# Attention scores as four 32-row fp32 tiles in place of a stacked fp32r operand filled by DMA

## The chip, the cores and the metric

The kernel runs on one core of a Trainium2 chip. Its time is that of the device, in microseconds, and the median of the runs counts. Names: PE is TensorE, ACT ScalarE, DVE VectorE, POOL GpSimd, SP SyncE (it only issues DMAs here). fp32r is a second way to read fp32 operands, issued as one matmul; a matmul of plain fp32 is issued as two instructions.

## What is computed

The reference is one transformer block with adaptive layer norm on x of 2 x 1024 x 128 in fp32. Cut to what matters here:

```
h = layernorm(x) * (1 + ca) + sa
q, k, v = split(h @ c_attn_w.T + c_attn_b)               # 16 heads of 8 channels
q_lat, k_lat, v_lat = q @ q2l_w.T + q2l_b, k @ kv2l_w.T + kv2l_b, v @ kv2l_w.T + kv2l_b   # 32 latents
q_lat, k_lat = rope(q_lat), rope(k_lat)
att = softmax(causal((q_lat @ wqk_w.T + wqk_b) @ k_lat.T * 32**-0.5))
x = x + ga * ((att @ v_lat) @ l2o_w.T + l2o_b) @ cproj_w.T ...
x = x + gb * (layernorm, then the top 512 tokens of each batch through a 128-512-128 GELU block)
```

## The kernel before

Four heads make a unit, so there are 8 units (u = 0 to 7), 4 for each batch. A unit has two halves of 512 queries (the later half first) and 12 chunks of 128 keys: 8 for the later half, 4 for the earlier. The causal mask cuts the chunks to 512, 512, 512, 512, 512, 384, 256, 128 and 512, 384, 256, 128 query columns. All engines run the same written order, `STEPS`, made by `plan` from assumed costs; the units are pipelined: while unit t has its scores, softmax and values, unit t+1 has its row maxima and unit t+2 its projections.

The way of one unit: `hT` (normalised x, transposed) is projected to q and k (L990), split into high and low parts (L413, L713) and written to DRAM (`q8_scratch`, L341). For each unit SP loads 96 rows back (`load_s8`, L333). Eight fp32r matmuls map them to latents, plain and rotated (`project`, L1061); ACT evicts them (L448), POOL makes the rope (`rotate`, L591 and L593), and q goes through `wqk` (L1067). Queries and keys are split again into high and low parts, `parts` (ACT L456 and L464, DVE L780, POOL L600). `load_half` then copies them by twelve DMAs a unit into `stack` (L353): for each head 96 rows, query high, low, high against key high, high, low, so that one fp32r matmul over 96 rows gives a product of nearly fp32 precision.

`max_scores` (L1083, with a bf16 mask matmul on diagonal blocks, L1086) makes scores into one of the banks 4, 5, 7 only for DVE's row maxima (`row_max`, L788). The negated maxima, split in two parts, are transposed (`turn`, L1095), copied (L480), and loaded by four small DMAs for each half into rows 96 and 97 of `stack` (`load_rows`, L363), against rows of ones. `scores` (L1107) then makes scores less maximum in one fp32r matmul over 128 rows for each head, ACT takes the exponential of two heads at a time (L472, 192 instructions), POOL zeroes the diagonal's upper part (L634), and `values` (L1121) multiplies by v in four column tiles of 32, one for each head, in plain fp32, two chunks later:

```python
for n in range(2):
    j = 2 * pair + n
    ins = mm(E[pair][:, n, 0:w], st[:, 1, j, 128 * k:128 * k + 128],
             st[:, 0, j, 512 * q + off:512 * q + 512], start=True, stop=True)
...
for j in range(G):
    ins = mm(O[32 * j:32 * j + 32, off:512], vu[t % 2][:, k, j, :], probs[:, c % RING, j, 0:w],
             start=(k == 0), stop=(c in LAST), skip_group_check=True)
```

A bank of 4, 5, 7 is given out in turn, and PE waits until its last content was read (`bank_free`). The work after attention (`LATE` in the last two units, then `TAIL`) is done for quarters of 512 tokens: output map, x1, second norm, router scores, `compare` (DVE, 30 instructions for each batch) and `rank` (PE), and the block of two matmuls, f1 (L1171) and f2 (L1180). The quarters of the first batch have f1 and f2 inside unit 7, those of the second in the tail.

## Time and profile before

| | us |
|---|---|
| median of 3 runs (527.69 to 528.9) | 528.49 |
| profiled execution, its span | 527.0 |
| first exponential starts | 97.9 |
| unit 0, units 1 to 5, unit 6, unit 7 (exponentials of 24 each) | 49.0, 241.1, 52.9, 43.3 |
| last exponential to the end | 42.8 |
| mean granted clock of TensorE, share of 2.4 GHz | 0.873 |

The span runs from the first to the last instruction of the profiled execution. A matmul's record has its true start, but its end is modelled and reaches past the next start, so paces are read from start to start. A wait names the engine and line that came last.

### The profile page before, as it was taken

How to read it: one execution, taken by the hardware profiler on the slowest of the kernel's cores; microseconds unless marked ns; L12 is line 12 of the kernel's file. 1: busy time of each engine (PE TensorE's matmuls, PEld its weight loads, DVE VectorE, ACT ScalarE, POOL GpSimd, SP SyncE). 2: the span in 40 equal slices, each digit the busy share in tenths (PEclk: the TensorE clock that was granted, in tenths of full speed). 3: DMA queues.
4: the chain of work that ended last, by engine and by line, in shares of the span. 5: the costliest groups of instructions: out<-in, count | busy, mean ns of one | idle time of the engine just before them, and what ended most of it. 6: DMA issues, size and time to landing. Idle time of an engine off the chain costs nothing.

```text
span 527.0 us, 6950 instructions
## 1 busy us (share of the span) xinstructions
PE 413.2 (78%) x2354; PEld 242.6 (46%) x2354; DVE 309.4 (59%) x671; ACT 269.0 (51%) x398; POOL 196.9 (37%) x184
## 2 busy tenths in 40 slices
PE   0872688389959986995999599969959978988695
PEld 0640445254535544452555345444525554455545
DVE  5684388257726853782577168537825683620767
ACT  2353134346536672664565366736634477754260
POOL 8000255224635564467246355434610100013720
PEclk9995558669978996998799799979998998999688
DMA  9089972990595279129815952791099000000011
GB/s 282 36 262 219 156 121 61 124 119 20 92 130 64 61 96 124 22 71 128 106 25 90 124 64 62 96 124 23 3 133 109 0 2 2 1 1 0 2 41 42
DMA packets 22915, 42.64 MB, mean 81 GB/s; under 512 B 2368, under 2 KB 7136, under 8 KB 22720
## 3 DMA queue, kind: packets, MB, share of 16 engines
q1 hardware_dynamic: 22288, 40.78, 49.4%
q10 hardware_dynamic: 592, 1.41, 0.8%
q8 instruction: 20, 0.33, 0.3%
q14 instruction: 15, 0.12, 0.1%
HBM read 9.68 MB, written 5.24 MB: 28 GB/s over the span
## 4 chain that ended last, share of the span: by engine, by line
PE 49%; DMA 24%; DVE 10%; SPq 8%; ACT 4%; issue 4%; DVEq 0%; ACTq 0%
DMA stack<-parts 22%; PE ps L1083 12%; PE ps L1121 10%; PE ps L1107 9%; SPq L353 5%; DVE pm L788 4%; SPq L363 3%; PE ps L1180 3%; PE ps L1171 3%; PE ps L1067 2%; DMA xs<-in_x 2%; PE ps L1086 1%; PE ps L1061 1%; ACT probs L472 1%; PE ps L990 1%
## 5 line engine op out<-in xcount | busy, mean ns | idle before, releaser
L788 DVE TENSOR_REDUCE pm<-ps 128x1 f32<-128x512 f32 (+3 forms) x304 | 193.1, 659 | 140.0 <-PE ps L1086 116.4
L472 ACT ACTIVATE probs<-ps 128x1024 f32<-128x1024 f32 (+1 forms) x192 | 152.1, 811 | 129.3 <-PE ps L1107 129.0
L1083 PE MATMUL ps<-stack 96*128 96x512 f32 (+3 forms) x384 | 147.9, 436 | 64.0 <-DMA stack<-parts 57.3
L1083 PEld LDWEIGHTS ps<-stack 96*128 96x128 f32 x384 | 79.3, 223 | 129.4 <-issue 69.0
L591 POOL TENSOR_TENSOR rope<-rope,tables 128x512 f32<-128x512 f32 x56 | 71.0, 1275 | 145.8 <-ACT rope L448 145.8
L1107 PE MATMUL ps<-stack 128*128 128x512 f32 (+3 forms) x384 | 121.8, 404 | 2.2 <-ACT probs L472 1.8
L634 POOL TENSOR_SCALAR_AFFINE_SELECT probs<-probs 128x512 f32<-128x512 f32 x64 | 40.7, 636 | 152.5 <-ACT probs L472 152.5
L1121 PE MATMUL ps<-probs,vu 128*32 128x512 f32 (+3 forms) x768 | 82.9, 505 | 5.0 <-ACT oc L487 5.0
L1107 PEld LDWEIGHTS ps<-stack 128*128 128x128 f32 x384 | 71.0, 205 | 17.8 <-issue 8.4
L448 ACT ACTIVATE rope<-ps,consts 128x512 f32<-128x512 f32 x64 | 43.4, 686 | 36.1 <-PE ps L1061 35.7
L1086 PE MATMUL ps<-maskb,identb 128*128 128x128 bf16 (+2 forms) x176 | 51.2, 291 | 0.0
L593 POOL TENSOR_TENSOR rope<-rope 128x512 f32<-128x512 f32 x28 | 35.6, 1272 | 2.2
L1061 PE MATMUL ps<-s,wsplit 96*128 96x512 f32 x64 | 33.8, 543 | 2.1 <-DMA s<-q_scratch 1.4
L1086 PEld LDWEIGHTS ps<-maskb,identb 128*128 128x128 bf16 x176 | 19.2, 109 | 26.7 <-issue 20.6
L1121 PEld LDWEIGHTS ps<-probs,vu 128*32 128x32 f32 x768 | 15.7, 109 | 23.2 <-issue 10.5
L1067 PE MATMUL ps<-rope,weights 128*128 128x512 f32 x32 | 20.2, 716 | 5.5 <-DVE rope L916 5.5
L780 DVE SCALAR_TENSOR_TENSOR parts<-ps,bqk,parts 128x512 fp32r<-128x512 f32 x16 | 12.0, 750 | 14.4 <-ACT parts L456 14.3
L1061 PEld LDWEIGHTS ps<-s,wsplit 96*128 96x128 f32 x64 | 15.2, 239 | 9.0 <-issue 6.4
L600 POOL TENSOR_TENSOR parts<-rope,parts 128x512 fp32r<-128x512 f32 x14 | 17.9, 1279 | 2.0 <-ACT parts L464 2.0
L456 ACT ACTIVATE parts<-ps,bqk 128x512 fp32r<-128x512 f32 x16 | 11.0, 686 | 11.2 <-PE ps L1067 10.7
L1171 PE MATMUL ps<-late,weights 128*128 128x512 f32 x32 | 15.7, 636 | 0.4 <-ACT parts L521 0.4
L823 DVE RECIPROCAL recd<-ps 128x16 f32<-128x16 f32 x16 | 4.0, 250 | 20.1 <-PE ps L1130 20.1
(134 smaller groups left out, 368.3 us busy)
## 6 DMA issues: line engine op xcount, KB each, us to landing
stack<-parts SPq DMA_DIRECT2D x96, 256.0 KB, 10.2
s<-q_scratch SPq DMA_DIRECT2D x21, 256.0 KB, 4.5
q_scratch<-stack SPq DMA_DIRECT2D x2, 2048.0 KB, 9.8
xs<-in_x SPq DMA_DIRECT2D x4, 256.0 KB, 8.3
tables<-in_tables SPq DMA_DIRECT2D x1, 1024.0 KB, 10.6
stack<-stack SPq DMA_DIRECT2D x1, 1024.0 KB, 16.8
stack<-nmT SPq DMA_DIRECT2D x64, 4.0 KB
out_x<-late SPq DMA_DIRECT2D x4, 256.0 KB, 2.3
```

The lines of the kernel that those rows point to most:

```text
L448: nc.scalar.activation(rope[:, rot, rope_at(u, a, half)], ps[:, prep_bank(u, "proj", n), :], ACT.Identity, bias=bias).then_inc(proj_ev, 1)
L472: nc.scalar.activation(probs[:, c % RING, 2 * pair:2 * pair + 2, 0:w], E[pair][:, :, 0:w], ACT.Exp).then_inc(exp_done, 1)
L591: nc.gpsimd.tensor_tensor(r, r, table[:, n:n + 512], ALU.mult).then_inc(rope_step, 1)
L593: nc.gpsimd.tensor_tensor(rope[:, 0, n:n + 512], rope[:, 0, n:n + 512], rope[:, 1, n:n + 512], ALU.add).then_inc(rope_done, 1)
L634: nc.gpsimd.affine_select(out=p, in_=p, compare_op=ALU.is_ge, fill=0.0, base=0, pattern=[[0, G], [1, 128]], channel_multiplier=-1).then_in ...
L788: nc.vector.tensor_reduce(pm[v % 2][:, i // 4, i % 4, j:j + heads, part], ps[:, work(t, "max", m), 0:heads * w].rearrange("p (j n) -> p j ...
L1061: mm(bank_free("proj", n, u, bank=prep_bank(u, "proj", n)), wsplit[:, 2 * a + rot, :], s8[:, a, 512 * half:512 * half + 512], start=True, ...
L1083: ins = mm(bank[:, j, :], st[0:SR, 0, j0 + j, 128 * i:128 * i + 128], st[0:SR, 1, j0 + j, k0:k0 + w], start=True, stop=not diagonal, skip_ ...
L1086: ins = mm(bank[:, :, w - 128:w], identb[:], maskb[:].rearrange("p (o n) -> p o n", o=1).to_broadcast([128, heads, 128]), start=False, sto ...
L1107: ins = mm(E[pair][:, n, 0:w], st[:, 1, j, 128 * k:128 * k + 128], st[:, 0, j, 512 * q + off:512 * q + 512], start=True, stop=True)
L1121: ins = mm(O[32 * j:32 * j + 32, off:512], vu[t % 2][:, k, j, :], probs[:, c % RING, j, 0:w], start=(k == 0), stop=(c in LAST), skip_group ...
L1171: mm(bank_free("f1", k, f, bank=F1_BANK[k][f]), w1[:, 128 * f:128 * f + 128], h2T[:, n5], start=True, stop=True).then_inc(f1_mm, 1)
```

## The change

The kernel is written anew around the scores. `load_s8`, `load_half`, `load_rows`, the scratch in DRAM, `parts`, `stack` and both splits are gone; SP and ACT issue only the loads of the inputs and the stores of the output. The weights of q and k are multiplied with the latent maps once (`fold`, into `wf`, two matmuls for each of four groups), and `project` maps `hT` to latents directly, in plain fp32 over 128 rows. The latents of a unit lie head by head in 32 rows each; the ropes' results and `queries` are used as they are (`side`, in `qk`), so scores and maxima are plain fp32 matmuls over the 32 rows of one head. In a step the scores of two heads (rows 0 to 63 or 64 to 127) are issued beside the max scores of the other two; maxima of narrow blocks are no longer put together in one bank. The shift by the maximum is a second, accumulating fp32r matmul of each head over 32 rows (`shifts`), whose operand POOL makes from the transposed maxima (`spread`). The mask stays a bf16 matmul over 128 rows, one for each head.

Order: unit 0 starts with its earlier half, so only 6 of the 96 ranges of row maxima (128 queries of four heads against up to 512 keys) come before the first scores; the first 12 steps then have 18 ranges, 14 projections and 4 query maps, where a later step has one range. In a later unit, the two slots of a step have projections at its steps 0, 2, 4, 6 (two each) and the query map in the first slot of 3 and 9. The second batch's transposes and v go into unit 1, the gates into unit 1, their rows into unit 3; f1 and f2 of all four quarters go into the tail, after `compare` of the second batch; `rank` of the first batch comes at the end of the third step after its `compare`. The three banks 4, 5, 7 are still given out in turn; in the tail all but bank 6.

```diff
...
+def ranges_at(n):
+    if n < 4:
+        return ((6,), (7, 8), (9, 10), (11,))[n]
+    if n < 12:
+        return tuple(r for r in range(14, 24) if 4 + (r - 14) * 8 // 10 == n)
+    return (n + 12,) if n + 12 < NR else ()
...
+def step(n):
+    out, (first, second) = [], jobs_at(n)
+    mine = ranges_at(n)
+    for pair, jobs in ((0, first), (1, second)):
+        beside = [("max", (r, 1 - pair)) for r in mine[:1]]
+        out += [("scores", (n, pair))] + beside + [("shift", (n, pair))]
+        out += [("mask", x) for _, x in beside if diagonal(x[0])] + jobs
+        if not pair and n >= LAG:
+            out.append(("values", n - LAG))
+    for r in mine[1:]:
+        out += with_masks([("max", (r, 1)), ("max", (r, 0))])
+    if n == 3:
+        out += with_masks([("max", (12, 1)), ("max", (12, 0))]) + [("turn", 1)]
+        out += with_masks([("max", (13, 1)), ("max", (13, 0))])
+    out += [("turn", p) for p in range(2, NP) if turn_at(p) == n]
...
+for tasks, banks in ((FIRST + PRE, (0, 1, 2, 3, 4, 5, 7)), ([x for s in STEPS for x in s], (4, 5, 7)),
+                     (TAIL, (4, 5, 7, 0, 1, 2, 3))):
+    for n, task in enumerate(banked(tasks)):
+        BANK[task] = banks[n % len(banks)]
...
-            def load_half(u, half):
-                n, ph = slice(512 * half, 512 * half + 512), HALVES.index(half)
-                for done in (qH_done, qL_done, kH_done, kL_done):
-                    sp.wait_ge(done, 2 * u + ph + 1)
-                if u >= 2:
-                    sp.wait_ge(score_mm, 2 * (NC * (u - 2) + LAST[ph] + 1))
-                for a, rows in ((0, (0, 1, 0)), (1, (2, 2, 3))):
-                    for s, part in enumerate(rows):
-                        sp.dma_start(stack[u % 2][s * 32:(s + 1) * 32, a, :, n].bitcast(F32),
-                                     parts[:, part, n].bitcast(F32)).then_inc(half_in[half], 16)
...
+            def spread(p):
+                u, h = PHASES[p]
+                pool.wait_ge(nmT_done, p + 1)
+                if u >= 2:
+                    pool.wait_ge(score_mm, 2 * LAST[PHASE[u - 2, h]] + 2)
+                nc.gpsimd.tensor_tensor(shift[:, u % 2, h, :].rearrange("p (i n) -> p i n", i=4),
+                                        nmT[:, p % 2].rearrange("p (o n) -> p o n", o=1).to_broadcast([128, 4, 128]),
+                                        shm.rearrange("p (i o) -> p i o", o=1).to_broadcast([128, 4, 128]),
+                                        ALU.mult).then_inc(shift_done, 1)
...
+            def fold(g):
+                rows, bank = slice(32 * g, 32 * g + 32), bank_free("wf", g)
+                pe.wait_ge(wp_in, 16)
+                for a, w in ((0, wq), (1, wk)):
+                    ins = mm(bank[:, 256 * a:256 * a + 256], w[rows, :],
+                             wlat[rows, 2 * a:2 * a + 2, :].rearrange("p k m -> p (k m)"), start=True, stop=True)
+                ins.then_inc(wf_mm, 1)
...
+            def project(x):
+                u, a, h, rot = x
+                b, g = u // NG, u % NG
+                bank = bank_free("proj", x)
+                pe.wait_ge(wf_done, g + 1)
+                pe.wait_ge(hT_done, 2 * b + h + 1)
+                n, kind = T * b + 512 * h, 2 * a + rot
+                mm(bank, wf[:, g, 128 * kind:128 * kind + 128], hT[:, n:n + 512], start=True,
+                   stop=True).then_inc(proj_mm, 1)
...
+            def max_scores(r, pair):
+                p, i, part = RANGES[r]
...
+                q, k = qk[:, u % 3, 0, 128 * i:128 * i + 128], qk[:, u % 3, 1, 512 * part:512 * part + w]
+                for j in (2 * pair, 2 * pair + 1):
+                    rows = slice(32 * j, 32 * j + 32)
+                    ins = mm(bank_free("max", (r, j))[:, 0:w], q[rows], k[rows], start=True, stop=not diagonal(r),
+                             skip_group_check=True)
+                    if not diagonal(r):
+                        ins.then_inc(max_mm, 1)
+            def mask(r, pair):
+                w = width(r)
+                for j in (2 * pair, 2 * pair + 1):
+                    mm(bank_of("max", (r, j))[:, w - 128:w], identb[:], maskb[:], start=False, stop=True,
+                       skip_group_check=True).then_inc(max_mm, 1)
...
+            def scores(n, pair):
+                p, k, off = CHUNKS[n]
+                u, h = PHASES[p]
+                for j in (2 * pair, 2 * pair + 1):
+                    rows = slice(32 * j, 32 * j + 32)
+                    emptied(j)
+                    holds[j] = ("scores", (n, pair))
+                    mm(ps[:, j, 0:512 - off], qk[rows, u % 3, 1, 128 * k:128 * k + 128],
+                       qk[rows, u % 3, 0, 512 * h + off:512 * h + 512], start=True, stop=False, skip_group_check=True)
+            def shifts(n, pair):
+                p, k, off = CHUNKS[n]
+                u, h = PHASES[p]
+                pe.wait_ge(shift_done, p + 1)
+                for j in (2 * pair, 2 * pair + 1):
+                    rows = slice(32 * j, 32 * j + 32)
+                    ins = mm(ps[:, j, 0:512 - off], onesr[rows, :], shift[rows, u % 2, h, off:512], start=False,
+                             stop=True, skip_group_check=True)
+                ins.then_inc(score_mm, 1)
...
-            def max_scores(t, m):
...
-                    ins = mm(bank[:, j, :], st[0:SR, 0, j0 + j, 128 * i:128 * i + 128], st[0:SR, 1, j0 + j, k0:k0 + w],
-                             start=True, stop=not diagonal, skip_group_check=True)
...
-            def scores(t, c, pair):
-                _, q, k, off, w = CHUNKS[c]
-                st = stack[t % 2]
-                if NC * t + c >= 1:
-                    pe.wait_ge(exp_done, 2 * NC * t + 2 * (c - 1) + pair + 1)
-                for n in range(2):
-                    j = 2 * pair + n
-                    ins = mm(E[pair][:, n, 0:w], st[:, 1, j, 128 * k:128 * k + 128],
-                             st[:, 0, j, 512 * q + off:512 * q + 512], start=True, stop=True)
-                ins.then_inc(score_mm, 1)
...
```

## Rows read from the trace of the kernel before

**Rows 1.** The page: busy time by engine, and the chain that ended last.

```profile
PE 413.2 (78%) x2354; PEld 242.6 (46%) x2354; DVE 309.4 (59%) x671; ACT 269.0 (51%) x398; POOL 196.9 (37%) x184
...
PE 49%; DMA 24%; DVE 10%; SPq 8%; ACT 4%; issue 4%; DVEq 0%; ACTq 0%
```

**Rows 2.** Busy time by stage, us: stretch, its length, engines (instructions), TensorE clock, DMA.

```profile
0.00:97.90 97.90, 57.30 (x189) 35.52 (x190) 64.90 (x168) 34.47 (x61) 28.37 (x20) 0.77 0.71 160
97.90:146.90 49.00, 39.81 (x217) 22.92 (x216) 28.33 (x49) 27.01 (x39) 22.71 (x22) 0.84 0.63 86
146.90:388.00 241.10, 204.73 (x1181) 116.50 (x1182) 143.02 (x255) 137.38 (x200) 120.47 (x114) 0.91 0.59 80
388.00:440.90 52.90, 41.61 (x250) 24.29 (x249) 32.09 (x77) 26.87 (x36) 5.09 (x8) 0.90 0.37 45
440.90:484.20 43.30, 38.86 (x250) 21.95 (x253) 12.82 (x37) 29.11 (x41) 4.46 (x7) 1.00 0.01 1
484.20:527.00 42.80, 30.92 (x276) 21.43 (x268) 28.27 (x85) 14.14 (x22) 15.82 (x13) 0.79 0.09 26
```

**Rows 3.** The waits: who waited for whom, us in total, times, longest.

```profile
PE ps L1083 <- DMA stack<-parts: 57.3, 13, 10.6
...
PE ps L1083 <- DVE pm L788: 5.1, 11, 2.2
```

**Rows 4.** The chain that ended last in order of time: start us, us, what.

```profile
52.97 19.62 DMA stack<-parts
...
261.25 0.99 PE ps L1121 x8
...
509.11 3.63 PE ps L1171 x8
512.74 7.14 PE ps L1180 x64
```

**Rows 5.** The timeline of TensorE, 263.4 to 266.7 us: start, us, instructions, idle before.

```profile
263.50 0.50 PE L1083 MATMUL ps<-stack 96*128 96x512 f32 x1 [0.47 <-DVE pm L788]
...
264.30 0.40 PE L1083 MATMUL ps<-stack 96*128 96x512 f32 x1
264.54 0.39 PE L1061 MATMUL ps<-s,wsplit 96*128 96x512 f32 x1
...
265.24 0.40 PE L1083 MATMUL ps<-stack 96*128 96x512 f32 x1
265.57 1.06 PE L1121 MATMUL ps<-probs,vu 128*32 128x512 f32 x8
266.56 0.50 PE L1083 MATMUL ps<-stack 96*128 96x512 f32 x1
```

**Rows 6.** The timeline of all engines, 262.5 to 265 us.

```profile
262.51 0.23 PE L1086 MATMUL ps<-maskb,identb 128*128 128x128 bf16 x1
...
262.55 0.47 PE L1061 MATMUL ps<-s,wsplit 96*128 96x512 f32 x1
262.78 0.69 DVE L788 TENSOR_REDUCE pm<-ps 128x1 f32<-128x512 f32 x1 [0.20 <-PE ps L1086]
...
264.04 1.39 DVE L788 TENSOR_REDUCE pm<-ps 128x1 f32<-128x512 f32 x2 [0.37 <-PE ps L1083]
```

**Rows 7.** Groups by line and form: busy us, mean ns of one | idle before.

```profile
L591 POOL TENSOR_TENSOR rope<-rope,tables 128x512 f32<-128x512 f32 x56 | 71.0, 1275 | 145.8 <-ACT rope L448 145.8
...
L1121 PE MATMUL ps<-probs,vu 128*32 128x512 f32 x384 | 51.8, 611 | 5.0 <-ACT oc L487 5.0
...
L1121 PE MATMUL ps<-probs,vu 128*32 128x384 f32 x128 | 13.6, 498 | 0.0
...
L861 DVE SCALAR_TENSOR_TENSOR tables<-late,scol 128x128 bf16<-128x128 f32 x8 | 2.7, 344 | 0.0
...
L859 DVE TENSOR_SCALAR rope<-late,scol 128x896 bf16<-128x896 f32 x2 | 1.6, 811 | 0.1
```

**Rows 8.** The timeline of all engines, 10 to 26 us.

```profile
18.05 3.55 PE L990 MATMUL ps<-probs,extra 128*128 128x512 f32 x4 [0.53 <-ACT probs L421]
```

More of the change, by code:

```diff
@@ new lines, in with_masks @@
+def with_masks(tasks):
+    out = []
+    for kind, x in tasks:
+        out.append((kind, x))
+        if kind == "max" and diagonal(x[0]):
+            out.append(("mask", x))
+    return out
+def step(n):
[13 more added lines that the diff above has]
+    out += [("turn", p) for p in range(2, NP) if turn_at(p) == n]
+    out += [("norm", p) for p in range(NP - 1) if LAST[p] + LAG + 1 == n]
+    return out + ONCE.get(n, [])
@@ new lines, with banked @@
+PRE = with_masks(BEFORE)
+STEPS = [step(n) for n in range(NN)]
+FIRST = [("mod", 0), ("wf", 0), ("bias", 0), ("bias", 1), ("bias", 2), ("bias", 3), ("T", 0),
+         ("proj", (0, 0, 0, 0)), ("proj", (0, 0, 0, 1)), ("proj", (0, 1, 0, 0)), ("proj", (0, 1, 0, 1)),
+         ("T", 1), ("wf", 1), ("wqk", (0, 0)),
+         ("proj", (0, 0, 1, 0)), ("proj", (0, 0, 1, 1)), ("proj", (0, 1, 1, 0)), ("proj", (0, 1, 1, 1))]
+def banked(tasks):
+    out = []
+    for kind, x in tasks:
+        if kind == "max":
+            out += [(kind, (x[0], 2 * x[1] + n)) for n in range(2)]
+        elif kind == "f1":
+            out += [(kind, (x, f)) for f in range(FT)]
+        elif kind in ("proj", "wqk", "turn", "norm", "T", "v", "wf", "mod", "bias", "map", "rows", "yT", "x1", "zT",
+                      "router", "compare", "rank", "f2"):
+            out.append((kind, x))
+    return out
@@ L955, in _, with task @@
-            for kind, k in TAIL:
-                if kind == "norm":
-                    norm(NU - 1, 1)
-                else:
-                    late(kind, k)
+            def task(kind, x):
+                if kind == "max" and not diagonal(x[0]) or kind == "mask":
+                    row_max(*x)
+                elif kind == "norm":
+                    norm(x)
+                elif kind == "v":
+                    v_copy(x)
+                    if x == 1:
+                        load_values(0)
+                elif kind == "values" and x % 12 == 1 and x // 12 + 1 < NU:
+                    load_values(x // 12 + 1)
+                elif kind == "T":
+                    normalise_first(x)
+                elif kind == "gates":
+                    gates()
+                elif kind == "map":
+                    output_map(x)
+                elif kind in ("x1", "z", "compare", "rank", "f2", "fin"):
+                    late(kind, x)
@@ L970, in transposes @@
                 for n in range(4):
[L971 removed]
+                    ins = nc.tensor.transpose(bank[:, 128 * n:128 * n + 128], zn[:, 4 * i + n, :], ident)
                 ins.then_inc(zn_tr, 1)
[L974 to L979 removed]
```

1299 lines of the change are left out of this document (597 added, 702 removed).

## The prediction

> **What bounds the kernel now.** I read the page first. PE is busy 78% of the span and has 49% of the chain that ended last; DMA has another 24% of that chain and no other engine comes near [rows 1]. Next the stages [rows 2]: the first 97.9 us bring no exponential, unit 0 takes 49.0, units 1 to 5 241.1 (48.2 each), unit 6 52.9, unit 7 43.3, the tail 42.8. They add up to the profiled span of 527.0. The reader should see two kinds of loss there: the granted clock is 0.77 in the first stage and 0.91 in units 1 to 5, and DMA is busy 0.71 and 0.59. Then the waits: PE stood 57.3 us before L1083 for the copies into `stack`, up to 10.6 at a time [rows 3], about 7 a unit; in the first stage one such copy alone holds the chain for 19.62 [rows 4]. So the loop is bound by PE plus one DMA wait a unit, the start by DMA. The change takes every such DMA away and pays on PE.
>
> **Prices on PE.** At full clock, start to start, a 512-column fp32r matmul takes 0.24 (264.30 to 264.54) [rows 5]; I use 0.23, 0.18, 0.12, 0.11 for 512, 384, 256, 128 columns. Plain fp32 of 512 columns takes 3.63 for four, 0.9 each [rows 4]. Four column tiles of plain fp32 side by side take 0.99 to the next work, the time of one [rows 4]: 0.88 without the change of tiling behind them. By width, 51.8 us for 48 visits against 13.6 for 16 is 0.23 per 128 columns [rows 7], so 0.88, 0.66, 0.45, 0.24. No row shows four *row* tiles. They could be as free as column tiles (0.88) or wait for each other (4 x 0.88 = 3.5); I take 0.88, since the column tiles, issued in the same way, are the nearest row. A change of tiling costs 0.10 going in (265.24 to 265.57 against 0.23) and, going out, 0.11 plus a weight load that is no longer hidden, 0.50 against 0.40 [rows 5]. So 0.1 to 0.2; I take 0.15.
>
> **A steady unit, after.** Scores and maxima: 24 visits of four tiles, 12 at 512 columns and 4 at each other width, 12 x 0.88 + 4 x (0.66 + 0.45 + 0.24) = 16.0. Shifts: two heads side by side, 12 x 0.23 + 4 x 0.41 = 4.4. Values 8.0. Eight projections, now plain fp32, 8 x 0.9 = 7.2. Query maps 2 x 0.9 = 1.8. Masks 32 x 0.04 (262.51 to 262.55 [rows 6]) = 1.3, transposes 1.1. Sum 39.8. Before it was: 96 fp32r products 17.6, values 8.0, projections 8 x 0.23 = 1.9, maps 1.8, masks 0.9, transposes 1.1, sum 31.3. The splits on ACT, DVE and POOL that go away were not on the chain, so their removal is worth nothing; POOL's two `spread` of about 1.28 [rows 7] replace two subtractions of the same size. DVE gets 48 reductions a unit in place of 38, about 26 us instead of 24, and loses 1.5 of splitting; it has 53 to do it in. The memsets that go to POOL lie beside the loading of the inputs; if they did not, they would cost some 3.
>
> Changes of tiling: before, 2 for each `values`, 24 x 0.15 = 3.6. After, a step with diagonal masks or jobs goes row, full, column, row, full, row: 5 changes in ten steps, 2 to 3 in the other two, 55 in all, 8.2.
>
> A new wait: the three banks. A step hands out four banks in turn, two for each pair of heads, so the fourth tile of a step's first group needs the bank whose maximum was made in the group just before. A bank is back 0.2 (263.50 to 264.04, less 0.23 of columns and 0.1 of weights) + 0.69 (reduction) + 0.03 (263.47 to 263.50) = 0.92 after its matmul [rows 5, 6]; PE has only the shift, 0.23, to fill that. The wait of 0.7 stands ahead of the shift and `values`, since PE takes its instructions in order: behind the waiting tile stand the shift, the exponential on ACT that it releases, and two further groups; where a mask lies between, a little less. In the eight steps of a unit whose second slot has no job, about 0.6 each: 4.8. Elsewhere a projection covers most of it.
>
> Unit: 39.8 + 8.2 + 4.8 = 52.8; I take 53 against 48.2. The DMA wait and the half-clock time it brought are inside the 48.2, so this is already net of the gain.
>
> **The other stages.** *First scores.* The first quarter of `hT` is ready at about 17 (now 18.05, where L990 starts [rows 8]). Four projections, the first two at half clock (3.55 for two [rows 8]), take until 22; DVE turns q and k (three operations of 0.7 each) by 23.5; query map 0.9 and ACT 0.7: 25; four more projections: 28. Four ranges of maxima bound by DVE, 16 reductions of 0.69 and less, 36; then PE has a map, two projections, eight small value matmuls and a range before `turn`: 41; ACT 0.25, POOL 1.28 and hand-overs: 44. Bounds 40 to 50. So 54 us go at the start.
>
> *Unit 0.* 53 plus six more ranges, mostly without scores beside them (9), six projections (5.4), two maps (1.8), two folds (1), more changes of tiling (3): 73.
>
> *Units 1 to 5.* 5 x 53, plus 11 for what was in the first stage: transposes and values of the second batch and DVE's eleven dependent gate operations in unit 1 (7), the rows in unit 3 (4).
>
> *Unit 6.* No jobs: 53 - 9.0 - 1; the late work costs about 6 (today 52.9 against 48.2 in spite of lost jobs [rows 2]): 49.
>
> *Unit 7.* Scores without maxima beside them leave half the tiles empty, but a visit lasts as long: 16.0 + 4.4 + 8.0 + 24 x 0.15 = 32. Second norm's transposes, router, `compare`, `rank`: 7. `rank` follows after steps of 1.9, 1.2 and 3.4, while `compare` needs 16 x 0.34 + 14 of up to 0.81 [rows 7], about 12 on DVE; PE waits 5.5. Together 45.
>
> *Tail.* 42.8, plus f1 and f2 of the first batch, which were in unit 7: 2 x 3.63 + 7.14 [rows 4] = 14.4. The chain of norm and router runs ahead of f1 in PE's order, so it hides none of this: 57.
>
> **Sum.** 44 + 73 + 276 + 49 + 45 + 57 = 544. The median of the runs lies 1.5 above the profiled span, so 545.5.
>
> **A rule from the Trainium skill.** The rows show four column tiles in the time of one [rows 4, 5]. The Trainium skill, "TensorE: Matmul & The Clock Gate", section on packing small matmuls, gives a measured gain of 3.07 for four row tiles of 32 rows and 512 columns, not 4. By that figure a visit takes a third longer, a unit 4.8 more, and the sum would be about 584; no row here bears on row tiles.
>
> **Rivals.** (1) *Faster.* The price is one number, the steady unit, and it decides: 17 us over the seven units that have maxima is 2.4 each, so below about 50.6 the change wins. That happens if the ring of banks does not bind (the shift and masks run while the tile waits, and DVE is early): 53 - 4.8 = 48.2, and the sum is 544 - 7 x 4.8 = 510, 512 as a run. For it: PE waited only 5.1 in eleven times for L788 before [rows 3]. Against it: there, a bank was asked for every third matmul with scores between them; now two tiles at once. (2) *Row tiles do not run side by side.* Fully serial visits add 24 x 3 x 0.67 = 48 a unit, over 900 in all; tiles that hold each other up by a third of a visit add 24 x 0.22 = 5.3 a unit, 42 in all, 587. For it: only that no row shows row tiles; against it: the column tiles. The Trainium skill's figure of 3.07, above, lies near the second case. (3) *The clock.* It fell to 0.77 and 0.79 in the stages with idle PE [rows 2]. If PE, now without the DMA waits, stays below full clock as units 1 to 5 do at 0.91, the steady unit's array time grows by a tenth, about 4 a unit, to some 575.
>
> **How the numbers follow.** Forecast, slower with the unit near 53: 0.45. Row tiles mostly serial: 0.07. Row tiles a third held up, or the clock: 0.10. Faster by (1) or by cheaper changes of tiling: 0.34. Within 0.2% (what a measurement of this kernel can tell from no change): 0.04. So slower 0.62, same 0.04, faster 0.34. Range: below, 0.1 instead of 0.15 for 55 changes (2.8 a unit) together with half the bank wait (2.4) gives 544 - 7 x 5.2 + 1.5 = 509, and a start at 40 makes 505. Above, 0.2 for a change of tiling and the wait in all twelve steps add 2.8 + 2.4 a unit, 582, and a start at 50 makes 588; I go to 590. Left out: serial tiles and the far end of faster, about 2 in 10. The likeliest case's own range is 530 to 575.
>
> **What would show it.** The first exponential at 40 to 50 and no DMA between inputs and output; the granted clock near 1.0 from unit 0 on. 24 visits a unit with the first instructions of four row tiles starting within some tens of nanoseconds (serial tiles: 0.4 apart). PE waiting for `row_max` about 0.6 at the head of most steps. Units 1 to 5 at 53 each, unit 0 near 73, a tail near 57. Wrong if the steady unit is under 50, or if DVE or ACT turns out to hold the chain.

## The result, and the profile after

The changed kernel takes **600.58 us** (median of 4 runs, 596.18 to 602.74) where the kernel before takes 528.64 (4 runs beside them): ratio **1.133, 95% interval 1.129 to 1.137**. The prediction said slower, 545.5, with 505 to 590 as its range. The direction was right; the loss is 72 us where 17 were forecast, and the time lies outside the range. Here and below a ratio leaves out executions more than 1.5% above the quickest of their kernel, which medians do not, and none is given where only one is left. The profiled execution has a span of 596.9 us, and it is the one that the rows below show.

The page after (busy time by engine; three lines of the busy tenths in 40 slices; the chain that ended last, by engine):

```profile
PE 554.8 (93%) x3682; PEld 246.6 (41%) x3682; DVE 296.1 (50%) x714; ACT 255.6 (43%) x359; POOL 200.4 (34%) x202
...
PE   6999989999889999999989998999999999686895
...
PEclk9997768979899999999979997999999967956798
DMA  8000000000000000000000000000000000000002
...
PE 88%; DVE 8%; ACT 2%; issue 1%; DMA 1%; POOL 0%; DVEq 0%; ACTq 0%
```

Against [rows 1] the DMA has left the chain (24% before, 1% now), and PE has gone from 49% to 88% of it. So what the change set out to remove is gone. But PEclk falls to 6 and 7 tenths in slices in which the line above it shows PE busy for 9 tenths of the time.

The same stretches as in [rows 2], by stage after (start:end, length, busy us of PE, of its weight loads, of DVE, ACT and POOL, granted clock, DMA share, GB/s): up to the first exponential, units 0 to 7, the tail.

```profile
0.00:49.40 49.40, 41.84 (x176) 23.66 (x177) 27.96 (x99) 13.74 (x23) 14.99 (x20) 0.97 0.26 86
49.40:142.00 92.60, 90.58 (x467) 35.63 (x468) 40.57 (x85) 33.70 (x48) 33.30 (x31) 0.83 0.00 1
142.00:205.80 63.80, 58.17 (x429) 25.09 (x430) 34.98 (x87) 29.03 (x41) 22.11 (x22) 0.97 0.00 1
205.80:259.50 53.70, 53.70 (x399) 21.39 (x400) 28.89 (x60) 27.45 (x38) 25.49 (x28) 1.00 0.00 1
259.50:320.50 61.00, 59.45 (x407) 23.47 (x408) 30.27 (x62) 29.13 (x41) 25.63 (x24) 0.94 0.00 1
320.50:378.80 58.30, 56.77 (x399) 22.48 (x400) 30.40 (x60) 27.47 (x38) 25.63 (x24) 0.94 0.00 1
378.80:432.60 53.80, 53.80 (x402) 21.48 (x406) 28.75 (x60) 27.49 (x39) 22.11 (x22) 1.00 0.01 1
432.60:481.80 49.20, 48.59 (x413) 22.01 (x405) 31.26 (x83) 24.91 (x34) 7.12 (x10) 1.00 0.01 1
481.80:537.60 55.80, 47.52 (x317) 20.67 (x320) 17.57 (x43) 22.38 (x32) 15.81 (x14) 0.70 0.00 1
537.60:596.90 59.30, 44.36 (x288) 30.73 (x288) 25.44 (x84) 20.29 (x30) 8.23 (x7) 0.82 0.07 18
```

The reader should first look at units 2 and 5, the two with nothing but steady work: 53.7 and 53.8 us at a granted clock of 1.00, where the prediction's unit is 53. Then at the clock of the others. The clock has two levels, so the time at half clock is twice (1 - granted clock) x length, and where PE is busy in it, half of that is lost. The last two columns of this table are worked out so:

| stage | predicted | measured | (1 - clock) x length | rest |
|---|---|---|---|---|
| first exponential | 44 | 49.4 | 1.5 | 47.9 |
| unit 0 | 73 | 92.6 | 15.7 | 76.9 |
| units 1 to 5 | 276 | 290.6 | 9.1 | 281.5 |
| unit 6 | 49 | 49.2 | 0 | 49.2 |
| unit 7 | 45 | 55.8 | 16.7 | 39.1 |
| tail | 57 | 59.3 | 10.7 | 48.6 |
| sum | 544 | 596.9 | 53.7 | 543.2 |

The rest is the prediction's sum to within 1 us, but that is partly luck: errors in single stages cancel, and the predicted tail starts from 42.8 us at a clock of 0.79, so some 9 us of lost clock are in the 544 already. Of the miss of 53 us that leaves at most 45 for the clock (its column is an upper bound where PE stood idle at half clock, as for some of unit 7 and the tail) and 8 for work and waits. The experiments test whether the clock is the cause.

**What PE did before the clock fell.** The timeline of PE after, two groups of unit 7 with two row tiles each, at either level of the clock (start, us, instructions):

```profile
485.64 2.08 PE L1008 MATMUL ps<-qk 32*128 32x512 f32 x4
486.73 1.42 PE L1017 MATMUL ps<-shift,onesr 32*128 32x512 f32 x2
...
502.12 1.13 PE L1008 MATMUL ps<-qk 32*128 32x512 f32 x4
502.68 0.80 PE L1017 MATMUL ps<-shift,onesr 32*128 32x512 f32 x2
```

From the first scores to the shift it is 1.09 us at half clock and 0.56 at full. Unit 7 has scores without maxima beside them: two of four row tiles work, and PE counts as busy. In units 3 and 4 another thing stands ahead of the fall. The timeline of DVE, POOL and PE in unit 3:

```profile
299.00 0.19 DVE L694 TENSOR_REDUCE nm<-pm 128x16 f32<-128x32 f32 x1
299.07 1.26 POOL L519 TENSOR_TENSOR rq<-rp 128x512 f32<-128x512 f32 x1
299.23 1.14 DVE L697 CAST nmx<-nm 128x16 fp32r<-128x16 f32 x1
300.30 2.34 POOL L561 TENSOR_TENSOR xs<-xs,bc 128x1024 f32<-128x1024 f32 x1
300.40 2.27 DVE L699 TENSOR_TENSOR nmx<-nm,nmx 128x16 fp32r<-128x16 f32 x1
...
303.33 0.69 PE L984 MATMUL ps<-qk 32*128 32x512 f32 x1 [1.53 <-DVE pm L684]
...
319.71 0.20 DVE L697 CAST nmx<-nm 128x16 fp32r<-128x16 f32 x1
319.95 0.18 DVE L699 TENSOR_TENSOR nmx<-nm,nmx 128x16 fp32r<-128x16 f32 x1
```

DVE's two operations of 0.20 and 0.18 take 1.14 and 2.27 when they lie beside POOL's, and end with them. The next row maximum is late, the bank is not back, PE stands 1.53 us; 2.4 us after it goes on, at 305.69, the clock falls for 6.8 us.

### The profile page after: what moved, and what is told of

Its sections match the earlier page's. It is cut to its first block, busy times and chain, and to the rows that moved or that the text cites. A ratio compares the mean times of both kernels' runs of the same rounds, so it can differ in the third digit from the quotient of the medians.

```text
span 596.9 us, 9462 instructions
## 1 busy us (share of the span) xinstructions
PE 554.8 (93%) x3682; PEld 246.6 (41%) x3682; DVE 296.1 (50%) x714; ACT 255.6 (43%) x359; POOL 200.4 (34%) x202
## 4 chain that ended last, share of the span: by engine, by line
PE 88%; DVE 8%; ACT 2%; issue 1%; DMA 1%; POOL 0%; DVEq 0%; ACTq 0%
PE ps L1008 23%; PE ps L984 15%; PE ps L1033 12%; PE ps L961 11%; PE ps L992 5%; PE ps L1017 4%; PE ps L971 3%; PE ps L1069 3%; PE ps L1104 2%; DVE pm L684 2%; PE ps L1041 1%; PE ps L1092 1%; PE ps L926 1%; DVE nmx L699 1%; PE ps L935 1%
## 5 line engine op out<-in xcount | busy, mean ns | idle before, releaser
L984 PE MATMUL ps<-qk 32*128 32x512 f32 (+3 forms) x768 | 230.8, 560 | 6.5 <-DVE pm L684 6.4
L1008 PE MATMUL ps<-qk 32*128 32x512 f32 (+3 forms) x768 | 185.4, 565 | 1.2 <-ACT probs L404 1.0
L1017 PE MATMUL ps<-shift,onesr 32*128 32x512 f32 (+3 forms) x384 | 120.8, 623 | 0.0
L508 POOL TENSOR_TENSOR rp<-rp,tables 128x512 f32<-128x512 f32 x60 | 75.4, 1268 | 96.0 <-ACT rp L381 96.0
L984 PEld LDWEIGHTS ps<-qk 32*128 32x128 f32 x768 | 87.4, 191 | 42.7 <-DVE pm L684 26.9
L1008 PEld LDWEIGHTS ps<-qk 32*128 32x128 f32 x768 | 61.9, 194 | 92.1 <-ACT probs L404 46.5
L961 PE MATMUL ps<-hT,wf 128*128 128x512 f32 x128 | 74.2, 673 | 1.0 <-ACT hT L371 1.0
L381 ACT ACTIVATE rp<-ps,bl 128x512 f32<-128x512 f32 x60 | 41.2, 687 | 16.1 <-PE ps L961 14.0
L1017 PEld LDWEIGHTS ps<-shift,onesr 32*128 32x128 f32 x384 | 39.2, 198 | 16.9 <-issue 15.3
L992 PE MATMUL ps<-maskb,identb 128*128 128x128 bf16 x256 | 37.1, 227 | 0.0
L1033 PEld LDWEIGHTS ps<-probs,vu 128*32 128x32 f32 x768 | 15.7, 111 | 51.6 <-issue 41.4
L961 PEld LDWEIGHTS ps<-hT,wf 128*128 128x128 f32 x128 | 21.9, 206 | 25.6 <-issue 19.4
L971 PE MATMUL ps<-rq,weights 128*128 128x512 f32 x32 | 21.4, 756 | 0.0
```

The source lines that it names most:

```text
L381: nc.scalar.activation(rp[:, n % 2, rot, :], bank_of("proj", x), ACT.Identity, bias=bl[:, u % NG, 2 * a + rot:2 * a + rot + 1]).then_inc(p ...
L508: nc.gpsimd.tensor_tensor(r, r, tables[:, h, rot, :], ALU.mult).then_inc(rope_step, 1)
L961: mm(bank, wf[:, g, 128 * kind:128 * kind + 128], hT[:, n:n + 512], start=True, stop=True).then_inc(proj_mm, 1)
L971: mm(bank, wqk, rq[:, PHASE[u, h] % 2, :], start=True, stop=True).then_inc(wqk_mm, 1)
L984: ins = mm(bank_free("max", (r, j))[:, 0:w], q[rows], k[rows], start=True, stop=not diagonal(r), skip_group_check=True)
L992: mm(bank_of("max", (r, j))[:, w - 128:w], identb[:], maskb[:], start=False, stop=True, skip_group_check=True).then_inc(max_mm, 1)
```

## The experiments

**Theory A**: the work on PE was sized rightly, and the miss is time at half clock, which follows waits of PE (such as those of 1.53 and 5.72 us) and stretches in which half of the array's rows are empty. **Rivals**: the clock follows something else; or the row tiles, the bank ring or the changes of tiling cost more than priced. Medians are of 4 or, where said, 10 runs, and all ratios are to the kernel before.

### 1. Unit 7 with its empty row tiles filled

```
-        beside = [("max", (r, 1 - pair)) for r in mine[:1]]
+        beside = [("max", (r, 1 - pair)) for r in mine[:1]] or [("fill", (n, 1 - pair))]
...
+                for j in (2, 3) if pair else (0,):
+                    rows, bank = slice(32 * j, 32 * j + 32), (7, None, 4, 5)[j]
...
+                    mm(ps[:, bank, 0:512 - off], qk[rows, u % 3, 1, 128 * k:128 * k + 128],
+                       qk[rows, u % 3, 0, 512 * h + off:512 * h + 512], start=True, stop=True, skip_group_check=True)
...
```

> Leaves nothing out; it adds idle work: in unit 7, where no maxima stand beside the scores, one or two further 32-row tiles of the same width run beside each pair's scores (rows of the other pair, into the three banks of the ring, never read). Theory A (the work was sized rightly and the miss is time at half clock; in unit 7 the clock falls and stays low because half of the array's rows are empty): the added tiles cost nothing themselves, since tiles of different rows run side by side; the granted clock of unit 7 rises from 0.70 to above 0.85 and the unit shortens from 57.1 to 47 to 50 us, the whole kernel to about 592. Rival B (the clock falls after a wait of PE, here 0.98 us before the unit's first scores and 5.7 us before the rank, and these stay): unit 7 stays at 56 to 58, the whole near 600. Rival C (row tiles do hold each other up): unit 7 gets 3 us or more longer.

Measured: 591.73 us (586.97 to 597.37), ratio 1.114 [1.107, 1.122]. Unit 7 in the windows, with 379 matmuls where there were 317:

```profile
478.20:525.90 47.70, 40.44 (x379) 19.05 (x383) 17.51 (x43) 22.47 (x31) 14.95 (x14) 0.93 0.00 1
```

More work on PE makes the unit 8.1 us shorter, at a clock of 0.93 instead of 0.70. Rival B would leave it at 56 to 58, rival C make it longer. The other profiles agree: in the five other kernels without the fill unit 7 stands at 0.69 to 0.76, in the eight others with it at 0.85 to 1.00. So filling the rows raises the clock, as theory A says; it does not always keep it up, since in run 8 unit 7 still falls to 0.85. Nor is the fill free: by length x clock the unit takes 44.4 where it took 39.1, so some 5 us of what the clock gave went into the added tiles and their waits for banks.

### 2. Unit 0 in another order

```
         out += [("mask", x) for _, x in beside if diagonal(x[0])] + jobs
+        out += with_masks([("max", (r, 1 - pair)) for r in mine[1:]])
         if not pair and n >= LAG:
             out.append(("values", n - LAG))
-    for r in mine[1:]:
-        out += with_masks([("max", (r, 1)), ("max", (r, 0))])
...
```

> Leaves nothing out; only the order in unit 0 changes: the ranges of row maxima that stood alone at the end of a step (two tiles, half of the array, each waiting for a bank) now stand between the step's masks and its projections, one pair in each half of the step. Theory A: a bank is back while other work runs, which saves 3 to 5 us at full clock, and with fewer half-empty stretches the clock of unit 0 rises from 0.83 to 0.9 or more, another 5 to 8: unit 0 from 92.6 to about 81, the whole to about 589. Rival B (the falls in unit 0 come from waits for DVE, whose operations are held up while POOL works, at 79.6 to 81.2): 3 to 5 us only, the clock stays at 0.83, the whole near 596.

Measured: 595.72 us (584.46 to 597.32). Units 0 and 1:

```profile
46.90:132.30 85.40, 83.65 (x467) 33.08 (x468) 40.66 (x85) 33.75 (x48) 33.31 (x31) 0.90 0.00 1
132.30:200.20 67.90, 62.29 (x429) 26.56 (x429) 35.01 (x87) 29.00 (x40) 22.13 (x22) 0.90 0.00 1
```

Unit 0 is 7 us shorter and unit 1 is 4 longer, all by the clock: without it unit 0 is 85.4 x 0.90 = 76.9, as before. So no wait for a bank was saved, against both theories. Nor does the run settle the cause in unit 0: in run 1, whose unit 0 is that of the changed kernel, it took 89.5 at 0.87. There the falls differ from execution to execution. Inconclusive.

### 3. The residual constants three steps later

```
-        37: [("rows", 1)], 38: [("rows", 2)], 40: [("map", 2)], 42: [("constants", 0)], 54: [("constants", 1)],
+        37: [("rows", 1)], 38: [("rows", 2)], 40: [("map", 2)], 45: [("constants", 0)], 57: [("constants", 1)],
```

> Leaves nothing out; POOL's two wide additions of the residual constants and the two scalings of the second weights start three steps later in units 3 and 4, so that they no longer lie beside DVE's operations on the row minima, one of which took 2.27 us there against 0.55 in units 2 and 5. PE waited 1.53 us for it in each unit, and in each unit one stretch of 6.8 us at half clock followed within 4 us. Theory A (a wait of that length costs the clock as well): units 3 and 4 go from 61.0 and 58.3 to about 56 and 53.7, together 8 to 10 us, the whole to about 591. Rival B (the wait alone): 3 us, the stretches at half clock stay, the whole near 597.5.

Measured: 590.31 us (586.16 to 592.47), ratio 1.114 [1.107, 1.121]. Units 3 and 4:

```profile
259.50:315.90 56.40, 56.39 (x407) 22.63 (x408) 28.57 (x62) 29.14 (x42) 25.62 (x24) 1.00 0.00 1
315.90:369.60 53.70, 53.70 (x399) 21.41 (x400) 28.64 (x60) 27.46 (x38) 25.62 (x24) 1.00 0.00 1
```

9.2 us come back for two waits of 1.53, and both units run at full clock. Theory A said 8 to 10, rival B 3. A wait of 1.53 us cost 4.6 here.

### 4. The projections in fp32r

```
-        wf = sb("wf", [128, NG, 512])
+        wf = sb("wf", [128, NG, 512], F32R)
-        hT = sb("hT", [128, B * T])
+        hTr = sb("hT", [128, B * T], F32R)
...
-                mm(bank, wf[:, g, 128 * kind:128 * kind + 128], hT[:, n:n + 512], start=True,
+                mm(bank, wf[:, g, 128 * kind:128 * kind + 128], hTr[:, n:n + 512], start=True,
...
```

> Changes the precision of part of the computation: the turned tokens and the folded weights are rounded to fp32r, and the 64 projections run as fp32r; the second norm's output and the second layer's results get other buffers for that. All else stays. It prices the part of the change that makes the projections plain fp32. By the prediction's term, 0.9 against 0.23 each, a unit with eight projections shortens by 5.4 us, the whole by 43 to about 557. Rival: the projections also covered the wait for a bank (0.6 each) and kept the array full, so that half of it is given back in waits or in clock: 20 to 25, the whole near 577.

Measured: 586.07 us (575.62 to 588.38). Units 0, 2 and 4:

```profile
43.50:136.30 92.80, 91.09 (x453) 38.50 (x453) 39.55 (x85) 32.61 (x47) 33.31 (x31) 0.72 0.00 1
198.70:249.70 51.00, 50.77 (x391) 21.75 (x391) 29.05 (x60) 26.88 (x39) 25.53 (x28) 1.00 0.01 1
309.00:367.90 58.90, 56.95 (x391) 24.23 (x391) 30.62 (x60) 26.87 (x39) 25.66 (x24) 0.86 0.00 1
```

Of the 43 us 14.5 come back by the median, less than the rival's 20 to 25, and 25.0 by the quickest of the four executions. A steady unit lost 2.7, half of the 5.4; in the profiled execution unit 0 lost work and not a microsecond of time, since its clock fell from 0.83 to 0.72. By span x clock of the profiled executions (596.9 x 0.910 = 543.2 and 583.8 x 0.868 = 506.7) 36 us of work went away, and 23 came back as time lost to the clock. (Run 8's expectation puts these at 32 and 16, which was worked out wrongly.)

### 5. Three waits taken away by order

```
-ONCE = {1: [("wf", 2)], 6: [("wf", 3)], 13: [("T", 2)], 15: [("T", 3)], 17: [("v", 2)], 19: [("v", 3)],
+ONCE = {1: [("wf", 2)], 6: [("wf", 3)], 12: [("zn", 2)], 13: [("T", 2)], 14: [("zn", 3)], 15: [("T", 3)], 17: [("v", 2)], 19: [("v", 3)],
...
-        91: [("weights", 0)], 92: [("rank", 0)]}
+        91: [("weights", 0)], 95: [("rank", 0)]}
...
```

> Leaves nothing out. Three waits of PE are taken away by order: DVE's normalisation for the second batch stands one step ahead of the transposes that need it (PE waited 2.41 us twice in unit 1), and the rank of the first batch stands at the last step of unit 7 instead of four steps earlier (PE waited 5.72 us for the comparisons). The waits alone are 10.5 us. Theory A (a wait is paid twice, once as itself and once in the clock that falls behind it): the stretch of 23.9 us at half clock that begins behind the rank's wait shortens or goes, and the 3.4 us in unit 1; 15 to 20 us in all, the whole to about 582. Rival B (the falls have another cause, such as the half-empty array of unit 7): 10 us, the whole near 590, with the same stretches at half clock.

Measured: 584.26 us (583.75 to 586.0), ratio 1.103 [1.099, 1.107]: 16.3 for 10.5 of waits. Units 1 and 7:

```profile
140.40:199.90 59.50, 58.28 (x429) 25.43 (x430) 36.98 (x87) 28.76 (x41) 22.20 (x22) 1.00 0.00 1
478.50:523.70 45.20, 41.88 (x253) 17.57 (x253) 17.39 (x41) 22.23 (x32) 16.88 (x14) 0.76 0.00 1
```

Unit 7 lost 10.6 for a wait of 5.7. It is still at 0.76, with its rows half empty: the wait and the empty rows were each paid for. Unit 1 lost 4.3 for two waits of 2.41, so there nothing came back beyond the waits. Nor does the clock fall behind every wait: in the changed kernel it fell at 152.1, just behind the first of these two (149.51 to 151.92), and not behind the second (165.14 to 167.55), while in run 7 a wait of only 0.79 (until 183.10) has 10 us at half clock behind it. Which waits cost the clock, no run here settles.

### 6. The first layer in the gaps of the tail

```
-TAIL = [("yT", 2), ("norm", NP - 1), ("x1", 2), ("yT", 3), ("z", 2), ("x1", 3), ("z", 3),
-        ("zT", 2), ("router", 2), ("zT", 3), ("router", 3), ("compare", 1),
-        ("f1", 0), ("gelu", 0), ("f1", 1), ("gelu", 1), ("f2", 0), ("f1", 2), ("gelu", 2), ("f2", 1),
+TAIL = [("yT", 2), ("norm", NP - 1), ("x1", 2), ("yT", 3), ("z", 2), ("x1", 3), ("f1", 0), ("z", 3),
+        ("zT", 2), ("gelu", 0), ("router", 2), ("zT", 3), ("f1", 1), ("gelu", 1), ("router", 3), ("f2", 0),
+        ("compare", 1), ("f1", 2), ("gelu", 2), ("f2", 1),
```

> Leaves nothing out; only the tail's order changes: the first two blocks of the second network's first layer, whose input is ready in unit 7, stand between the steps of the last norm and router instead of behind them. The prediction added 14.4 us to the tail for these blocks, because nothing hid them there. PE is idle for 14.9 of the tail's 59.3 us and at half clock for 21.7. If the blocks fill the idle time, the tail loses 5 to 7 us at full clock and some 3 to 5 more from the clock: about 49, the whole near 590. Rival: the longer chain of ACT (the table of gelu between the square roots) delays norm and router by as much, and the tail stays at 57 to 59.

Measured: 590.29 us (588.78 to 595.01), ratio 1.115 [1.109, 1.121]. The tail:

```profile
535.90:587.50 51.60, 40.53 (x288) 29.26 (x287) 25.27 (x84) 19.22 (x30) 8.27 (x7) 0.90 0.08 21
```

From 59.3 to 51.6, of which the clock gave up to 59.3 x 0.18 - 51.6 x 0.10 = 5.5. So most of the gain is again clock; the gaps themselves hide some 2 us, where 5 to 7 were expected.

### 7 and 8. All five, in fp32 and with fp32r projections

> Leaves nothing out; all five changes of order and filling together (filled array in unit 7, rows between projections in unit 0, later constants, waits away, first layer in the tail's gaps), in plain fp32. Theory A: at full clock throughout, the profiled execution of the changed kernel would be some 543 us, worked out as its span less half of its 107 us at half clock; 10 of that are waits that now go. With 30 to 40 us left at half clock (the first stage, unit 0, the tail) the sum is 545 to 555. Rival (the clock is cut back because PE does more work, whatever its gaps): what one stretch gains another gives back, and the whole stays above 570.

> Changes the precision of part of the computation, as the run with fp32r projections did: turned tokens and folded weights rounded to fp32r and the 64 projections run as such, with all five changes of order and filling besides. Alone, fp32r projections took 32 us of work at full clock away and gave 16 of it back in 47 us more at half clock. Theory A: with the waits gone and the array filled less is given back: 525 to 535, about the kernel before. Rival: the clock falls again where PE has less to do, above 540.

Measured: run 7 552.86 us (552.07 to 556.6), ratio 1.045 [1.040, 1.051]; run 8 555.79 (544.54 to 561.82). Units 5 and 7 of run 7, then unit 0 of run 8, which profiled its quickest execution:

```profile
357.30:411.00 53.70, 53.70 (x402) 21.40 (x405) 28.66 (x60) 27.43 (x39) 22.11 (x22) 1.00 0.00 1
460.20:500.00 39.80, 36.95 (x319) 16.37 (x318) 17.45 (x42) 22.41 (x33) 16.01 (x14) 1.00 0.01 1
```

```profile
43.80:130.10 86.30, 84.55 (x453) 35.07 (x453) 39.66 (x85) 32.55 (x48) 33.34 (x31) 0.80 0.00 1
```

Run 7 is where theory A put it (545 to 555), at a mean clock of 0.978; 47.7 of the 72 us have come back, and nothing that the kernel computes was changed. By span x clock, 543.2 before the five changes and 550.3 x 0.978 = 538.2 with them, 41.6 of the 46.6 us between the two spans are the clock's. This is what shows the cause. What is left, 24 us, is the change's own balance: against [rows 2] the start is 50.4 us shorter and units 6 and 7 together 7.2, unit 0 is 33.3 and units 1 to 5 are 40.1 longer, and so is the tail by 7.5. Run 8's expectation fell: 30 us of PE's work less (542.8 x 0.937 = 508.6 against 538.2), and as a median nothing gained, by the quickest executions 7.5. Its unit 0 is longer than run 7's (82.3 at 0.94) with less to do.

### 9 to 14. The prices of the steady unit

All on run 7, whose units 3 to 5 stand at full clock. Run 9 has no masks, run 10 fp32r projections besides:

```
 def diagonal(r):
     _, i, part = RANGES[r]
-    return part == i // 4
+    return False
```

Run 11 has reductions of 128 columns, run 14 fp32r projections besides:

```
-  nc.vector.tensor_reduce(pm[:, PHASES[p][1], i % 4, j:j + 1, part], bank_of("max", (r, j))[:, 0:w], AX.X,
+  nc.vector.tensor_reduce(pm[:, PHASES[p][1], i % 4, j:j + 1, part], bank_of("max", (r, j))[:, 0:128], AX.X,
```

Run 12 has no shift, run 13 the short reductions of run 11 besides:

```
-                    ins = mm(ps[:, j, 0:512 - off], onesr[rows, :], shift[rows, u % 2, h, off:512], start=False,
-                             stop=True, skip_group_check=True)
...
```

> On the kernel with all five changes of order and filling. Leaves out the masks in front of the row maxima: the maximum of a diagonal block is taken over its masked entries too, which still bounds the row from above, so the softmax is shifted by another constant. By the prediction's terms a unit loses 32 masks of 0.04 (1.3) and the changes of tiling that only masks brought, about 14 of 55 at 0.15 (2.1): the steady unit goes from 53.7 to 50.3, the whole by some 27 from 553 to 526, beside the kernel before. Rival: the masks lay in the time in which PE waits for a bank anyway, and the wait takes their place: 52.5 to 53.5 a unit, the whole 545 or more.

> The same without masks, and with tokens and folded weights rounded to fp32r and the projections run as such (precision of that part changed). If both parts add up, a steady unit is at 50.8 less 3.4, 47.4, and the whole at 515 to 525 at the granted clock of the run before with fp32r; that would be a version faster than the kernel before. Rival: with less work between the maxima the wait for a bank grows by what is saved: 50 a unit and the whole near 540.

> On the kernel with all five changes. Leaves out part of the row maxima: each reduction reads the first 128 columns of its bank alone, 0.29 us where 512 columns take 0.69, so that a bank comes back up to 0.4 earlier; PE's work is the same. It prices the ring of three banks. By the prediction (PE waits 0.6 for a bank in eight steps of a unit) a steady unit loses 8 x 0.4 = 3.2, from 53.7 to 50.5, and the whole some 24. Rival (PE's work and its changes of tiling make up the unit and no bank is waited for): 53.5, the whole within 3 of 553.

> On the kernel with all five changes. Leaves out the shift: the scores go to the exponentials without the row maxima subtracted, the 24 pairs of one-row matmuls a unit are gone; the maxima, their transposes and the spread are still made. It prices the change's second matmul: by the prediction 4.4 a unit of array time, from 53.7 to 49.3, and 35 in all. Rival: the shift lies in the time in which the next group of row tiles waits for its bank, and only 1 to 2 a unit come back.

> On the kernel with all five changes. Leaves out the shift and, of each reduction, all but the first 128 columns. Theory A (without the shift PE only waits longer for a bank, with half of the array empty, and there the clock fell): with the bank back 0.4 earlier the shift is worth its 4.4, a steady unit goes from 50.7 (short reductions alone) to 46.5, units 2 and 5 have no stretch at half clock, and the whole comes to about 495. Rival (the shift is cheap because its two tiles run beside the last tiles of the maxima): 49 to 50 a unit, the whole near 515 to 520.

> On the kernel with all five changes. Precision changed as in the runs with fp32r projections, and of each reduction all but the first 128 columns left out. Theory A (the projections covered part of the wait for a bank): fp32r is now worth its full 5.4 a unit, 50.7 to 45.5. Rival (an fp32r projection costs more than 0.23, with its change of tiling and weight load): 2.9 as before, 47.8 a unit. The whole is 480 to 505, since the clock of unit 0 fell lower in both runs with fp32r projections.

| run | time, us | ratio | steady unit, us | taken off it: expected, us | measured, us |
|---|---|---|---|---|---|
| 9 no masks | 529.95 (10 runs) | 1.002 [0.999, 1.006] | 50.0 | 3.4 | 3.7 |
| 10 no masks, fp32r | 520.40 | 0.983 [0.979, 0.986] | 46.9 | 6.3 | 6.8 |
| 11 short reductions | 533.92 (10 runs) | 0.999 [0.995, 1.003] | 50.8 | 3.2 | 2.9 |
| 12 no shift | 558.26 | 1.052 [1.045, 1.058] | 52.6 | 4.4 | 1.1 |
| 13 no shift, beside 11 | 520.10 | 0.980 [0.974, 0.985] | 49.4 | 4.4 | 1.4 |
| 14 fp32r, beside 11 | 499.83 | 0.934 [0.928, 0.940] | 46.6 | 5.4 | 4.2 |

The steady unit is the window of a unit at a granted clock of 1.00, unit 5 (4 in run 12); its row in runs 9, 10, 11, 13 and 14, one execution each (that of run 12 stands further down):

```profile
341.70:391.70 50.00, 49.57 (x370) 19.56 (x374) 27.64 (x60) 27.46 (x39) 22.14 (x22) 1.00 0.00 1
```

```profile
328.90:375.80 46.90, 46.20 (x362) 19.75 (x366) 28.06 (x60) 26.68 (x39) 22.14 (x22) 1.00 0.00 1
```

```profile
333.10:383.90 50.80, 50.79 (x402) 20.86 (x406) 15.82 (x60) 27.38 (x39) 22.24 (x22) 1.00 0.00 1
```

```profile
330.80:380.20 49.40, 49.39 (x351) 18.46 (x350) 15.90 (x60) 27.23 (x38) 22.21 (x22) 1.00 0.00 1
```

```profile
310.40:357.00 46.60, 46.50 (x394) 20.07 (x397) 14.43 (x60) 26.67 (x38) 22.30 (x22) 1.00 0.01 1
```

Masks with their changes of tiling (run 9; in run 7 they take 2.8 of the 3.7 from start to start, the rest is shorter waits), and the slope of the wait for a bank (run 11), are priced within half a microsecond. The shift was not: taken away alone or with the bank's wait shortened, it is worth 1.1 to 1.4, so run 13 came out at its rival's end; its two tiles start 0.03 us behind the second halves of the scores and maxima. The fp32r projection is worth 4.2 with the bank's wait shortened and 2.7 without, so 1.5 goes into the wait for a bank, as theory A said, and about 1.2 of its price was too high, as the rival said: with the change of tiling behind it, it takes 0.34 to 0.45 us to the next start in run 14, not 0.23. Run 9 brings the change level with the kernel before. Run 10 is 1.7% quicker than the kernel before, 520.4, at the price of projections rounded to fp32r; the masks that it drops could be dropped before the change as well, which no run here tried.

Run 12 shows the clock once more. Its units 2, 4 and 5:

```profile
194.60:253.10 58.50, 58.50 (x352) 21.38 (x350) 28.78 (x59) 27.38 (x39) 25.43 (x28) 0.87 0.00 1
309.80:362.40 52.60, 52.60 (x352) 19.74 (x350) 28.77 (x60) 27.29 (x39) 25.55 (x24) 1.00 0.00 1
362.40:419.30 56.90, 56.90 (x351) 20.95 (x350) 28.77 (x61) 27.42 (x39) 22.06 (x22) 0.91 0.00 1
```

48 matmuls a unit less, PE busy in all of the time by the profile, and units of 58.5 and 56.9 where run 7 has 55.3 and 53.7. Taking work away did not make the kernel faster: 558.26 against 552.86, with ratios whose intervals overlap.

## Where the prediction was right, and where it failed

*The step that failed* is the clock: "the granted clock near 1.0 from unit 0 on" does not hold, and with it fall the numbers of unit 0, unit 7 and the sum. Apart from the first projections and the tail, whose 42.8 were taken at 0.79, the terms of the sum have nothing for time at half clock; up to 53.7 us were lost to it where some 9 were in the sum, and run 7, at 0.978, comes out at 552.86 against the forecast of 545.5. The working of unit 7 had the cause in its own words ("leave half the tiles empty, but a visit lasts as long"): a visit does last as long, and the clock falls under it. Rival (3) named the clock, but as a tenth on the array time of steady units (units 2 and 5, with nothing else in them, stayed at 1.00), 30 us in all, and shared a chance of 0.10 with another case. Runs 1, 3 and 5 show the loss in units 3, 4 and 7; in unit 0, the largest but one, it is read from the clock, and its trigger stays open (run 2). The direction was right for the reason given: the start is 48.5 us shorter, and the work added on PE takes more than that back, since by length x clock alone the changed kernel would stand at 543.2 against a span of 527.0.

*Row tiles side by side*: right. The timeline of PE after, one step of unit 2 (start, us, instructions):

```profile
211.91 0.70 PE L1008 MATMUL ps<-qk 32*128 32x512 f32 x2
211.92 0.70 PE L984 MATMUL ps<-qk 32*128 32x512 f32 x2
212.44 0.59 PE L1008 MATMUL ps<-qk 32*128 32x512 f32 x2
212.45 0.59 PE L984 MATMUL ps<-qk 32*128 32x512 f32 x2
212.47 0.80 PE L1017 MATMUL ps<-shift,onesr 32*128 32x512 f32 x2
212.88 0.59 PE L1008 MATMUL ps<-qk 32*128 32x512 f32 x2
213.10 0.58 PE L984 MATMUL ps<-qk 32*128 32x512 f32 x1
...
213.53 1.01 PE L984 MATMUL ps<-qk 32*128 32x512 f32 x2
...
214.38 0.59 PE L984 MATMUL ps<-qk 32*128 32x512 f32 x1
214.89 0.70 PE L961 MATMUL ps<-hT,wf 128*128 128x512 f32 x1
```

The first group's four tiles start their first halves within 0.02 us, their second halves 0.53 later, and the next group starts 0.97 after the first: one matmul's time (0.9 [rows 4]) for four. Rival (2) is out, the serial form and the one held up by a third. The second group is the other half of the picture: its two scores start together, its maxima 0.22 and 0.96 us later (the last is the second of the two in the line at 213.53), as their banks come back, and the next work starts at 214.89, 2.01 after the group. Of the 24 groups of unit 2 twelve start whole, and twelve have a tile that waits so. The Trainium skill, "TensorE: Matmul & The Clock Gate", section on packing small matmuls, has a gain of 3.07 for such tiles; this trace does not agree where the tiles start together: four then cost about as much as one.

*The steady unit*, 53 against 53.7, was right nearly piece by piece. Counted from start to start in unit 2, with the change of tiling behind each piece, the visits and their shifts would take 23.9 if all groups started whole; they take 6.1 more, which is the wait for banks (an estimate from the groups that start whole); then come values 9.4, projections 7.7, masks 2.8, query maps 2.1, transposes 1.5. Priced were 20.4 for visits and shifts, 4.8 for the wait, 8.0, 7.2, 1.3, 1.8 and 1.1, and 8.2 for all changes of tiling; these come to 7.6. The wait is longer than priced, and the price of a shift by itself was wrong: taken away it gives back 1.1 to 1.4 of its 4.4 (runs 12 and 13). Rival (1), faster since the ring doesn't bind, is out.

*The first exponential* came at 49.4, 5.4 late: the first scores started at 44.81, but two tiles of maxima stand between them and their shift, and waited for DVE until 46.70 and beyond. That is order within the step, which the prediction had not followed there; 1.5 of the 5.4 is clock. *Unit 0* is 4 over its 73 even without the clock, *units 1 to 5* 5.5 over. *Unit 7* had the rank's wait right (5.5; 5.72 measured), and is up to 5.9 under its 45 without the clock. *The tail* is 57 against 59.3, with about as much lost clock in the one as in the other; the claim that nothing hides the moved first layer held in that order, and run 6's order returned 7.7 of the 14.4, most of it as clock.

## What to carry to other kernels

When PE becomes the bound, price its waits and its half-empty groups at the clock that follows them, too: here a wait of 1.53 us cost 4.6, and filling idle row tiles with work that nobody reads gained 8 us, net of what the fill itself took. A cut in PE's work is not sure to be worth its time: of the 30 us in run 8 at most 7.5 came back, and the clock took the rest. Sum the stages at full clock, and then ask of each stage what PE does in its thinnest microseconds.

## What the runs showed of the hardware that was not expected

- The clock fell with PE busy throughout, to 0.87 and 0.91, in two units of run 12 in which the profile shows no gap in PE; and in unit 7, with half of the rows empty, it stayed at half from 483.2 to 500.2 while PE was busy. The Trainium skill, "TensorE: Matmul & The Clock Gate", section on a second failure mode by cycling through PSUM's queue, tells of a clock that swings where PE pauses often for a bank; run 12 against run 13, in which the bank comes back earlier and unit 5 stays at 1.00, fits that. But unit 2 of the changed kernel waits 6.1 us for banks at 1.00, and run 12's unit 4 stays at 1.00 too, so no run here shows it.
- DVE's cast and two-input operation on 16 elements a partition took 1.14 and 2.27 us beside POOL's two-input operations, 0.20 and 0.18 alone; the reductions were not touched (0.69 beside POOL and without). The Trainium skill, "SBUF — State Buffer", section on who interferes with whom, gives this as an exclusive lock on a port that the two engines share, which reductions don't use; the trace agrees, the held operations end with POOL's.
- In unit 0 the same instructions in the same order took 92.6 us in the changed kernel and 89.5 in run 1, at 0.83 and 0.87: the falls differ from execution to execution, and the times with them, in run 8 from 544.5 us at a mean clock of 0.937 to 561.8 at 0.917.
